# A new order of the steps on four engines of an eight-core Trainium2 layer kernel, with one gated product moved from VectorE to GpSimd

**Profile.** One profiled execution on the slowest core, in us unless ns is written; L12 is line 12 of the kernel. 1 busy time (PEld: TensorE's weight loads), 2 busy tenths in 40 slices (PEclk: granted clock), 3 DMA queues, 4 the chain that ended last, 5 costly groups with the idle time before them and its releaser, 6 DMA issues.

```text
span 193.2 us, 5713 instructions; the slowest of 8 cores (192.6 to 193.2 us)
## 1 busy us (share of the span) xinstructions
PE 182.8 (95%) x1985; PEld 144.7 (75%) x1985; DVE 172.1 (89%) x376; ACT 162.3 (84%) x496; POOL 111.8 (58%) x113
## 2 busy tenths in 40 slices
...
## 3 DMA queue, kind: packets, MB, share of 16 engines
...
## 4 chain that ended last, share of the span: by engine, by line
PE 75%; DVE 10%; ACT 5%; issue 4%; DMA 2%; SPq 1%; POOL 0%; DVEq 0%; ACTq 0%; POOLq 0%
PE ps L564 8%; PE ps L529 8%; PE ps L488 7%; PE ps L520 7%; PE ps L614 5%; PE ps L466 4%; PE ps L545 4%; PE ps L589 3%; PE ps L468 3%; PE ps L467 3%; PE ps L502 3%; PE ps L591 3%; PE ps L590 3%; PE ps L425 3%; PE ps L549 3%
## 5 line engine op out<-in xcount | busy, mean ns | idle before, releaser
L764 ACT ACTIVATE prob<-ps,nmax 128x128 f32<-128x128 f32 x128 | 45.0, 390 | 1.1 <-DVE nmax L1073 1.1
L1303 POOL TENSOR_TENSOR prob<-prob,lrec 128x1024 f32<-128x1024 f32 x13 | 25.5, 1965 | 18.0 <-DVE lrec L1080 17.9
L1299 POOL TENSOR_TENSOR qk_u<-qk_u,rn 128x512 f32<-128x512 f32 x29 | 30.9, 1090 | 2.7 <-DVE qk_u L1116 1.7
L764 ACT ACTIVATION_READ_ACCUMULATOR prob<-ps,nmax 128x1 f32 x128 | 29.5, 231 | 0.0
L1290 POOL TENSOR_TENSOR qk_u<-qk_u,qk_w 128x1024 f32<-128x1024 f32 x11 | 26.2, 2380 | 3.2 <-DVE qk_w L1109 3.2
L1073 DVE TENSOR_REDUCE nmax<-ps 128x8 f32<-128x1024 f32 x16 | 19.5, 1216 | 1.7 <-PE ps L520 1.6
L1099 DVE TENSOR_TENSOR qk_u<-ps,rot 128x1024 f32<-128x1024 f32 x16 | 19.4, 1212 | 0.8 <-ACT qk_sq L702 0.8
L488 PE MATMUL ps<-idf,qk_u 128*128 128x128 f32 x128 | 19.0, 277 | 0.5 <-ACT V L709 0.4
L1109 DVE TENSOR_TENSOR qk_w<-ps,rot 128x1024 f32<-128x1024 f32 x16 | 19.4, 1212 | 0.0
L1060 DVE TENSOR_REDUCE ss<-qk_sq 128x16 f32<-128x1024 f32 x16 | 19.2, 1202 | 0.0
L702 ACT ACTIVATE qk_sq<-ps 128x1024 f32<-128x1024 f32 x16 | 16.7, 1046 | 3.0 <-PE ps L468 2.8
(11 more groups left out here) (146 smaller groups left out, 498.3 us busy)
## 6 DMA issues: line engine op xcount, KB each, us to landing
...
w1s<-in_w SPq DMA_DIRECT2D x2, 341.0 KB, 10.2
...
```

Source lines behind the costliest of these rows:

```text
L764: last = f(prob[:, t, h, :], ps[:, bank_of[f"s_mm{t}", u] + h // 4, o], ACT.Exp, bias=nmax[:, t, h:h + 1], accum_out=lsum[:, t, h:h + 1])
L1299: g.tensor_tensor(x, x, r, ALU.mult).then_inc(sig[f"{'qk'[which]}_unit{t}"], 1)
L1303: g.tensor_tensor(prob[:, t], prob[:, t], lrec[:, t, :].unsqueeze(2).broadcast_to([128, HEADS, 128]), ALU.mult).then_inc(sig[f"s_norm{t}"], 1)
```

**Timings so far.**

| what | value |
|---|---|
| time, median of 3 runs | 195.71 us (195.25 to 196.05) |
| the profiled execution's own time | 194.97 us |
| its span from first to last instruction | 193.2 us |
| TensorE matmul busy | 182.8 us (95%) |
| VectorE busy | 172.1 us (89%) |
| ScalarE busy | 162.3 us (84%) |
| GpSimd busy | 111.8 us (58%) |
| granted TensorE clock of the cores | 0.995 to 1.000 |

**Reference program.**

```python
h = layernorm(x) * (1 + ca) + sa                      # sa..gb = silu(c) @ wmod
x_in, z = tanh(h @ Wx), sigmoid(h @ Wz)
a = exp(-softplus(sigmoid(dt(x_in))))
y = scan(h_t = a_t * h_(t-1) + (1 - a_t) * x_t)       # along the tokens
x = x + ga * (layernorm(y * z) * gamma + beta + h)
h = layernorm(x) * (1 + cb) + sb
for l in range(2):
    q, k, v = split(shift(h) @ wqkv[l])               # 8 heads of 64
    q, k = rotary_xpos(l2norm(q) * qs, l2norm(k) * ks)
    h = h + local_softmax_attention(q, k, v, window=64) @ wo[l]
    u, g = split((layernorm(shift(h)) * lg + lb) @ w1[l] + b1[l])
    h = h + (u * gelu(g)) @ w2[l] + b2[l]
out = x + gb * h
```

**Change tried.** The lists of all four engines are given in a new order, and many steps of the attention and feed-forward units change banks. Many small steps change engines between ScalarE, VectorE and GpSimd. Of the scan, `b_h.1` and `b_h.2` go from VectorE to ScalarE and `b_h.3` the other way, and `b_g.2`, a product of 128 x 256 numbers, goes from VectorE to GpSimd, for which GpSimd gets a new function. The number of table loads on ScalarE stays 16. The idle products go from 117 to 133; they still end ahead of `q_proj1.2`. The diff, cut to the starts and ends of the lists:

```diff
 ORDER = {
     "tensor": """
-        mod_mm.0@0+18~0 b_T0.0@1+5~1 outer_mm.0@0 b_x.0@2+1~2 b_z.0@3 b_T0.1@4 b_T0.2@5+2~6 gate_mm.0@6+6~6 b_dtmm.0@3
-        b_x.1@0 b_x.2@2 b_z.1@3 b_dtmm.1@0 b_z.2@1 b_dtmm.2@2 b_rows1.0@0 b_cols1.0@0+25~7 b_rows1.1@1 b_rows2.0@0+2~7
-        b_rows1.2@2 b_cols2.0@0+15~7 b_cols1.1@1 b_T0.3@0+7~7 q_proj0.0@3 b_rows2.1@1 b_cols1.2@2 b_x.3@5 q_proj1.0@6
-        b_z.3@2 b_cols2.1@1+10~0 b_rows2.2@0 b_dtmm.3@5 v_proj0.0@3 b1_mm.0@1 v_proj1.0@2 q_proj1.1@4 q_proj0.1@6
-        b_cols2.2@0+6~2 v_proj0.1@1 v_proj1.1@3 qT_mm1.0@2 kT_mm1.0@0 kT_mm0.0@3 b_rows1.3@0 qT_mm0.0@2 s_mm1.0@6
-        q_proj0.2@2 s_mm0.0@4 b_cols1.3@0 b_rows2.3@0+20~1 q_proj1.2@6 qT_mm1.1@2 kT_mm1.1@3 kT_mm0.1@1 b1_mm.1@4
-        qT_mm0.1@2 pT_mm11.0@5 pT_mm10.0@1 b_cols2.3@0 s_mm0.1@2 pT_mm00.0@4 pT_mm01.0@1 oT_mm1.0@5 oT_mm0.0@1
...
-        c_cols.6@5 c_up1.5@1 wo_mm.7@4 c_up0.6@1 c_rows.7@4 c_down.4@6 c_up2.6@3 c_up1.6@6 c_cols.7@4 c_down.5@5
-        c_up0.7@4 c_up2.7@5 c_up1.7@3 c_down.6@6 c_down.7@3""",
+        mod_mm.0@0+18~0 outer_mm.0@0+6~1 b_T0.0@1 b_x.0@2+6~2 b_z.0@3 b_T0.1@4 b_T0.2@5+2~5 gate_mm.0@0+4~6 b_dtmm.0@2
+        b_x.1@3 b_x.2@6 b_z.1@2 b_dtmm.1@3 b_dtmm.2@6 b_rows1.0@2 b_z.2@3 b_rows1.1@3+22~7 b_cols1.0@2+2~7 b_rows1.2@4
+        b_rows2.0@2+3~7 b_cols2.0@2+20~7 b_cols1.1@3+2~7 b_T0.3@2+10~7 q_proj0.0@5 b_rows2.1@2 b_cols1.2@4 q_proj1.0@0
+        b1_mm.0@4 b_x.3@3 b_z.3@2 b_cols2.1@4 v_proj1.0@7 b_rows2.2@3 b_dtmm.3@4 v_proj1.1@5 q_proj0.1@6 q_proj1.1@0
+        v_proj0.0@5 v_proj0.1@4 b_cols2.2@3 kT_mm1.0@5+18~2 b_rows1.3@4 qT_mm0.0@3+1~2 qT_mm1.0@5 kT_mm0.0@2
+        q_proj0.2@6 s_mm1.0@2 b_cols1.3@4+2~5 s_mm0.0@0 b_rows2.3@4 q_proj1.2@2+17~5 b1_mm.1@6 qT_mm0.1@7 kT_mm1.1@0
+        qT_mm1.1@6 kT_mm0.1@1 pT_mm10.0@7 pT_mm11.0@5 b_cols2.3@4 s_mm0.1@0 pT_mm01.0@7 pT_mm00.0@4 oT_mm1.0@5
+        q_proj0.3@2 oT_mm0.0@7 s_mm1.1@4 wo_mm.0@7 q_proj1.3@0 c_rows.0@7 qT_mm0.2@6 pT_mm01.1@2 pT_mm00.1@4
...
+        c_rows.7@3 c_up2.5@1 c_down.4@5 c_up1.6@4 c_up2.6@6 c_cols.7@3 c_up0.6@7 c_down.5@0 c_up0.7@3 c_up1.7@7
+        c_up2.7@6 c_down.6@0 c_down.7@6""",
     "scalar": """
         table_sig.0 half_tanh.0 table_exp.0 b_ln0.0 b_rstd0.0 b_h.0 b_ln0.1 b_rstd0.1 b_ln0.2 b_rstd0.2 table_sig.0
-        b_tanh.0 b_gate.0 b_dt.0 b_decay.0 b_tanh.1 b_xs.0 b_tanh.2 b_dt.1 b_decay.1 b_gate.1 b_dt.2 b_gate.2
-        b_decay.2 table_exp.0 b_ln1.0 b_rstd1.0 wq_hi.0 b_ln1.1 b_ln0.3 b_rstd0.3 b_ln2.0 b_rstd2.0 b_rstd1.1 h_hi.0
-        b_xs.1 b_ln1.2 b_rstd1.2 b_xs.2 b_h.3 qk_sq0.0 b_ln2.1 b_rstd2.1 b_xs.3 qk_sq1.0 table_sig.0 b_tanh.3 b_hB.1
-        b_dt.3 b_gate.3 h_hi.1 b_decay.3 table_exp.0 qk_ln.0 qk_r.0 qk_r2.0 b_ln2.2 b_rstd2.2 v_sb1.0 qk_sq1.1 v_sb0.0
...
-        table_gelu.0 c_gelu0.4 c_gelu2.4 c_gelu1.4 table_exp.0 c_ln.6 pT11.7 c_rstd.6 c_r2.6 table_gelu.0 c_gelu0.5
-        oT1.7 c_hi.6 c_gelu2.5 c_gelu1.5 table_exp.0 c_ln.7 c_rstd.7 c_r2.7 table_gelu.0 c_gelu0.6 c_hi.7 c_gelu1.6
-        c_gelu2.6 c_gelu0.7 c_gelu2.7 c_gelu1.7""",
+        b_gate.0 b_tanh.0 b_h.1 b_h.2 b_dt.0 b_decay.0 b_tanh.1 b_tanh.2 b_xs.0 b_gate.1 b_dt.1 b_dt.2 b_decay.1
+        b_decay.2 b_gate.2 table_exp.0 b_ln1.0 b_rstd1.0 b_xs.1 wq_hi.0 b_ln1.1 b_ln0.3 b_ln2.0 b_rstd2.0 b_ln1.2
+        b_rstd0.3 b_rstd1.1 h_hi.0 b_xs.2 b_rstd1.2 b_xs.3 qk_sq0.0 b_ln2.1 b_rstd2.1 qk_sq1.0 table_sig.0 b_tanh.3
+        b_hB.1 h_hi.1 b_gate.3 b_dt.3 v_sb1.0 b_decay.3 table_exp.0 qk_ln.0 qk_r.0 b_ln2.2 v_sb1.1 qk_r2.0 b_rstd2.2
+        qk_sq0.1 qk_sq1.1 b_hB.2 v_sb0.0 v_sb0.1 h_hi.2 kT1.0 w1_hi.0 qT0.0 qT1.0 qk_ln.1 qk_r.1 kT0.0 qk_r2.1 b_ln1.3
...
+        table_gelu.0 c_gelu0.4 c_gelu0.5 c_gelu1.5 table_exp.0 c_ln.7 c_rstd.7 c_r2.7 table_gelu.0 c_gelu2.5 c_gelu2.6
+        c_hi.7 c_gelu1.6 c_gelu0.6 c_gelu0.7 c_gelu1.7 c_gelu2.7""",
     "vector": """
-        silu_set.0 b_stats.0 consts_set.0 b_aggr.0 b_xn0.0 mod_first.0 b_stats.1 b_aggr.1 b_stats.2 b_aggr.2 b_xn0.1
-        b_xn0.2 b_h.1 b_stats.3 outer_set.0 b_h.2 vec_set.0 mod_set.0 b_w.0 b_scan.0 b_aggr.3 b_g.0 b_w.1 b_scan.1
-        b_st1.0 b_w.2 b_ag1.0 b_scan.2 b_xn1.0 b_g.1 b_g.2 b_x1.0 b_st1.1 b_ag1.1 b_st2.0 b_ag2.0 b_st1.2 b_ag1.2
-        b_xn2.0 b_xn1.1 b_hB.0 b_xn0.3 h_lo.0 b_xn1.2 b_x1.1 b_st2.1 b_x1.2 b_ag2.1 qk_ss0.0 rot_u0.0 b_xn2.1 rot_w0.0
-        rot_u1.0 qk_ss1.0 b_st2.2 rot_w1.0 b_ag2.2 b_w.3 rot1.0 b_scan.3 b_xn2.2 b1_set.0 b_g.3 qk_ss1.1 rot_u0.1
-        qk_ss0.1 rot_w0.1 b_st1.3 b_ag1.3 rot_u1.1 rot_w1.1 s_max1.0 b_xn1.3 s_max0.0 rot_u0.2 b_x1.3 rot_w0.2 b_st2.3
...
-        x_attn.7 c_act2.5 c_st.7 c_ag.7 x_ffn.4 c_na.7 c_nb.7 c_xn.7 o_comp.0 c_act0.6 c_lo.7 c_act1.6 x_ffn.5
-        c_act2.6 o_comp.1 c_act2.7 c_act0.7 c_act1.7 x_ffn.6 o_comp.2 x_ffn.7 o_comp.3""",
+        consts_set.0 b_stats.0 b_aggr.0 silu_set.0 b_xn0.0 mod_first.0 b_stats.1 b_aggr.1 b_stats.2 b_aggr.2 b_xn0.1
+        b_xn0.2 vec_set.0 b_stats.3 outer_set.0 mod_set.0 b_w.0 b_scan.0 b_aggr.3 b_g.0 b_st1.0 b_w.1 b_ag1.0 b_w.2
+        b_scan.1 b_scan.2 b_g.1 b_xn1.0 b_x1.0 b_st1.1 b_ag1.1 b_st2.0 b_ag2.0 b_st1.2 b_ag1.2 b_xn2.0 b_xn1.1 b_hB.0
+        b_xn0.3 h_lo.0 b_x1.1 b_h.3 b_xn1.2 b_st2.1 b_x1.2 b_ag2.1 qk_ss0.0 b_xn2.1 b1_set.0 qk_ss1.0 rot_u0.0
+        rot_w0.0 b_st2.2 rot_u1.0 b_ag2.2 rot_w1.0 b_w.3 rot1.0 b_scan.3 b_xn2.2 b_g.3 rot_u0.1 qk_ss1.1 qk_ss0.1
+        rot_w0.1 b_st1.3 b_ag1.3 rot_u1.1 rot_w1.1 b_xn1.3 s_max1.0 b_x1.3 rot_u0.2 s_max0.0 s_rec1.0 rot_w0.2 b_st2.3
...
+        oT0.7 oT1.7 c_na.6 c_nb.6 c_xn.6 c_act2.4 x_attn.7 c_act1.4 c_act0.4 c_st.7 c_hi.6 c_ag.7 c_act0.5 c_lo.6
+        c_na.7 c_nb.7 c_xn.7 x_ffn.4 c_act1.5 c_act2.5 o_comp.0 c_lo.7 c_act0.6 c_act1.6 x_ffn.5 c_act2.6 o_comp.1
+        c_act0.7 c_act2.7 c_act1.7 x_ffn.6 o_comp.2 x_ffn.7 o_comp.3""",
     "gpsimd": """
-        b_xh.0 wq_lo.0 b_xh.1 b_xh.2 rot_set.0 b_xh.3 rot_set.1 rot0.0 h_lo.1 qk_clip.0 qk_na.0 qk_nb.0 qk_nc.0
-        q_unit1.0 k_unit1.0 k_unit0.0 q_unit0.0 qk_clip.1 h_lo.2 rot0.1 qk_na.1 qk_nb.1 rot1.1 qk_nc.1 q_unit1.1
-        k_unit1.1 q_unit0.1 k_unit0.1 s_norm1.0 s_norm0.0 qk_clip.2 h_lo.3 rot0.2 qk_na.2 qk_nb.2 qk_nc.2 q_unit0.2
-        k_unit1.2 s_norm0.1 k_unit0.2 s_norm1.1 q_unit1.2 qk_clip.3 rot0.3 qk_na.3 qk_nb.3 qk_nc.3 k_unit0.3 q_unit1.3
...
-        s_norm1.7""",
+        b_xh.0 b_g.2 b_xh.1 wq_lo.0 b_xh.2 rot_set.0 rot_set.1 qk_clip.0 b_xh.3 h_lo.1 rot0.0 qk_na.0 qk_nb.0 qk_nc.0
+        q_unit1.0 k_unit1.0 q_unit0.0 k_unit0.0 h_lo.2 qk_clip.1 rot0.1 qk_na.1 rot1.1 qk_nb.1 qk_nc.1 k_unit0.1
+        k_unit1.1 q_unit0.1 q_unit1.1 s_norm1.0 s_norm0.0 qk_clip.2 h_lo.3 rot1.2 qk_na.2 qk_nb.2 qk_nc.2 s_norm0.1
+        q_unit0.2 k_unit1.2 k_unit0.2 q_unit1.2 s_norm1.1 qk_clip.3 rot0.3 qk_na.3 qk_nb.3 qk_nc.3 k_unit1.3 k_unit0.3
...
+        k_unit0.6 s_norm0.5 s_norm1.5 rot0.7 qk_clip.7 qk_na.7 qk_nb.7 qk_nc.7 k_unit0.7 k_unit1.7 s_norm0.6 s_norm1.6""",
 }
...
+            def b_gated(u):
+                B = scan_work(u)
+                pool.wait_ge(sig["b_scan"], u + 1)
+                pool.wait_ge(sig["b_gate"], u + 1)
+                g.tensor_tensor(B["gate"], B["gate"], B["decay"], ALU.mult).then_inc(sig["b_g"], 1)
+
...
-            step = {"qk_clip": clip, "qk_na": newton_a, "qk_nb": newton_b, "qk_nc": newton_c, "rot_set": rotation_tables, "b_xh": b_residual_h, "wq_lo": wq_low, "h_lo": h_low}
+            step = {"b_g": b_gated, "qk_clip": clip, "qk_na": newton_a, "qk_nb": newton_b, "qk_nc": newton_c, "rot_set": rotation_tables, "b_xh": b_residual_h, "wq_lo": wq_low, "h_lo": h_low}
```

More of the change, by code:

```diff
@@ L63 @@
-        q_proj0.2@2 s_mm0.0@4 b_cols1.3@0 b_rows2.3@0+20~1 q_proj1.2@6 qT_mm1.1@2 kT_mm1.1@3 kT_mm0.1@1 b1_mm.1@4
-        qT_mm0.1@2 pT_mm11.0@5 pT_mm10.0@1 b_cols2.3@0 s_mm0.1@2 pT_mm00.0@4 pT_mm01.0@1 oT_mm1.0@5 oT_mm0.0@1
-        q_proj0.3@4 s_mm1.1@0 q_proj1.3@6 wo_mm.0@2 qT_mm0.2@3 v_proj0.2@4 c_rows.0@0 pT_mm01.1@1 pT_mm00.1@2
-        v_proj1.2@5 kT_mm0.2@4 v_proj0.3@1 kT_mm1.2@5 pT_mm10.1@4 s_mm0.2@2 qT_mm1.2@0 pT_mm11.1@5 c_cols.0@4
-        s_mm1.2@6 oT_mm1.1@5 oT_mm0.1@0 c_up2.0@4 c_up0.0@2 wo_mm.1@0 kT_mm0.3@6 c_up1.0@7 qT_mm1.3@1 pT_mm01.2@0
@@ L68 @@
[L68 to L77, removed]
@@ L78 @@
-        pT_mm01.6@1 pT_mm10.6@4 pT_mm11.6@3 c_up0.4@7 s_mm1.7@0 oT_mm1.6@4 oT_mm0.6@2 c_cols.5@5 c_up2.4@4 wo_mm.6@2
-        pT_mm01.7@6 c_up1.4@0 c_rows.6@5 pT_mm00.7@2 c_up0.5@6 pT_mm11.7@1 pT_mm10.7@7 c_up2.5@3 oT_mm0.7@2 oT_mm1.7@4
-        c_cols.6@5 c_up1.5@1 wo_mm.7@4 c_up0.6@1 c_rows.7@4 c_down.4@6 c_up2.6@3 c_up1.6@6 c_cols.7@4 c_down.5@5
-        c_up0.7@4 c_up2.7@5 c_up1.7@3 c_down.6@6 c_down.7@3""",
+        mod_mm.0@0+18~0 outer_mm.0@0+6~1 b_T0.0@1 b_x.0@2+6~2 b_z.0@3 b_T0.1@4 b_T0.2@5+2~5 gate_mm.0@0+4~6 b_dtmm.0@2
@@ new lines @@
+        qT_mm1.1@6 kT_mm0.1@1 pT_mm10.0@7 pT_mm11.0@5 b_cols2.3@4 s_mm0.1@0 pT_mm01.0@7 pT_mm00.0@4 oT_mm1.0@5
+        q_proj0.3@2 oT_mm0.0@7 s_mm1.1@4 wo_mm.0@7 q_proj1.3@0 c_rows.0@7 qT_mm0.2@6 pT_mm01.1@2 pT_mm00.1@4
```

(59 more changed lines are left out.)

24 lines of the change are left out of this document (added).

**Predicted.** It took TensorE to bound the kernel from about 60 us on, so the gain had to come from the first 50 us: 0.2 + 0.4 + 0.4 - 0.3, about 0.7 us won, giving 195.0 us, range 193.6 to 196.9 us.

**Effect.** The kernel now needs 1.4% more time.

The changed kernel takes 198.25 us (median of 4 runs, 197.98 to 198.79) against 195.64 us for the kernel before (median of 4), a ratio of 1.0137 with a 95% interval of 1.0107 to 1.0167. The forecast was 195.0 us in a range of 193.6 to 196.9 us. Some runs, of the kernel before too, take several per cent longer with a lower granted clock on some cores; the times, medians and ratios here leave them out. The span of the profiled execution went from 193.2 to 195.9 us, at a granted clock of 0.995 to 1.000 before and of 1.000 on all eight cores after.

A forecast was written before the change was run, and what follows sets the result against it.

The forecast's parts named there:

- can only add waits: From about 60 us on, TensorE bounds: a new order can't win more than gaps of 0.3 and 0.1 us, only add waits.
- the gated product that leaves VectorE: In the front, moving the third sequence's gated product off VectorE wins 0.2 us of its 0.33 us.
- the earlier clip: In the front, GpSimd takes the first clip ahead of the low half of unit 1, winning 0.4 us.
- better waits between 40 and 60 us: Better-fitting waits in the front between 40 and 60 us win an estimated 0.4 us.
- 0.3 us lost on idle products: Sixteen more idle products take 1.8 us of TensorE time; most falls into waits, 0.3 us is lost.
- its strongest way to the slow side: Idle products delay the TensorE-bound stage by all 1.8 us, giving 197.2 us; chance of slower by over 0.5%: 0.23.
- the chain behind the last product: At the end, residual, output and store behind the last down product stay the same chain.

**Why the prediction was wrong.**

**The main cause.** The forecast was 195.0 us, a gain of about 0.7 us. The kernel got slower, 198.25 us against 195.64 us (ratio 1.0137, interval 1.0107 to 1.0167), because the new order makes TensorE stop in the stage behind 52 us, where TensorE sets the time. At equal useful work the changed kernel is 0.31 us late at 52 us and 2.72 us late at the end. The largest single piece, 0.8 us, was taken away by one exchange in VectorE's list, which brought the kernel to 197.43 us (ratio 1.0095, interval 1.0051 to 1.0139). Some 0.95 us more were reproduced by giving the kernel before the changed order from 106 us on alone (ratio 1.0054, interval 1.0008 to 1.0099). The remaining 0.65 us of that stage, 0.49 us of it about 57 us at a product that waited for GpSimd's normalised probabilities, are read from the trace and were not tried. More changes between products of different shape are not the cause: at their shortest they add up to an estimated 26.6 us before and 26.4 us after.

**The step that failed.** The prediction said that in the stage bound by TensorE a new order can win at most 0.4 us and "can only add waits", and then put zero for those waits into its sum. That term measured 2.4 us. TensorE's list of 221 steps in a new order with new banks was the greatest part of the change, and most of it stood in a stage with 0.29 us of gaps in 30 us, where a new wait can cost its full length, as the one of 0.8 us did. The prediction spent its whole sum on the front.

**The front.** 0.2 us for the gated product that leaves VectorE, 0.4 us for the earlier clip, 0.4 us for better waits between 40 and 60 us and 0.3 us lost on idle products were to give 0.7 us. In the two traces the first query product behind the last idle products starts at 52.17 us before and at 52.49 us after, and counted from a scan product at 12 us, which leaves out the uneven start, after 40.17 and 40.30 us: nothing was won in sum. The gated product alone was about the right size: with it back on VectorE the front is 0.3 us longer in the trace, and the kernel takes 198.57 us (ratio 1.0133, interval 1.0060 to 1.0205) against 198.25 us, too near to tell apart by time. The other two gains didn't show.

**The idle products.** The prediction counted 0.3 us for the sixteen more, and its strongest way to the slow side was that all of them delay TensorE, with 197.2 us. The side was right and the way wrong. With sixteen taken out at the last place that has any, ahead of that query product, the kernel took 200.65 us (ratio 1.0232, interval 1.0171 to 1.0294), 2.4 us more: TensorE sat idle for 1.93 us there, waited for the same exponentials, and the granted clock fell to 0.50 for about 7 us on three of eight cores. A core that kept its clock had a span of 195.7 us, as in the changed kernel, so these products lie in a wait and cost nothing.

**The largest stop.** A VectorE step on 128 x 2 numbers, with a median of 158 ns, took 1009 ns and ended within 0.01 us of a GpSimd product that had been running since 0.9 us before it. It stands in the chain that frees a PSUM bank for the next scores, and TensorE waited 0.82 us for that bank. One place later in VectorE's list, where GpSimd was waiting, it took 0.15 us and the stop was gone. The Trainium skill, page "SBUF — State Buffer", section "Who interferes with whom", says that a VectorE instruction with two SBUF inputs contends with a GpSimd instruction that reads SBUF, and that the one which comes second is blocked until the first is done; with that the trace agrees (0.15 us beside 1.01 us). Each step has one length in a plan of the order, but here the length depends on what GpSimd does at that moment.

**Not every stop is worth its length.** The stop of 0.48 us ahead of the query transposes of unit 6 vanished when the key copy that frees their bank moved from ScalarE to VectorE, and 0.43 us of it came back within two score steps, with an attention product waiting for ScalarE's copy of V. That copy was no earlier (9.13 against 9.09 us from the same point), since ScalarE had sat idle for 0.41 us for sums that come by way of GpSimd from VectorE, which now had the key copy to do first. So the stop was traded for another one. The stop of 0.8 us at 75 us was not given back at all in 115 us.

**The end.** That the chain behind the last product stays the same was right: from the issue of the last store to the end both traces have 2.8 us.

**What stays open.** The changed order from 158 us on alone cost 0.3 us by the trace of an undisturbed core and 0.43% (interval 0.15% to 0.71%) by the times; which of its moves does it was not tried. Nor was the share of each smaller stop between 106 and 158 us. No kernel was run with all the large stops mended.
